# Attention blocks: first scores ahead of the last value products, the MLP's first norm and transposes inside the last attention tile, and a new layout of the shared area

### Which function is being tuned?

```python
def _sparse_attention(x, src, dst, wq, bq, wk, bk, wv, bv, wo, bo):
    q = (x @ wq + bq).reshape(N, H, Dh) * Dh ** (-0.5)
    k = (x @ wk + bk).reshape(N, H, Dh)
    v = (x @ wv + bv).reshape(N, H, Dh)
    scores = jnp.einsum('ehd,ehd->eh', q[src], k[dst])
    smax = jax.ops.segment_max(scores, src, num_segments=N)
    ex = jnp.exp(scores - smax[src])
    denom = jax.ops.segment_sum(ex, src, num_segments=N)
    attn = ex / denom[src]
    out = jax.ops.segment_sum(attn[:, :, None] * v[dst], src, num_segments=N)
    return out.reshape(N, D) @ wo + bo
...
for i in range(4):
    y = _cond_layer_norm(x, cond, s1_w[i], s1_b[i], b1_w[i], b1_b[i])
    y = _sparse_attention(y, src, dst, wq[i], bq[i], wk[i], bk[i], wv[i], bv[i], wo[i], bo[i])
    x = x + y
    y = _cond_layer_norm(x, cond, s2_w[i], s2_b[i], b2_w[i], b2_b[i])   # (x-mean)*rstd * (1+cond@s2) + cond@b2
    y = jax.nn.relu(y @ m_w1[i] + m_b1[i]) @ m_w2[i] + m_b2[i]
    x = x + y
```

### What does the change do?

The area is laid out anew (wk before wq; log counts and probabilities of a buffer side by side), and the loads of the log counts wait for the last K or Q product in place of the last V product. The first score product is put ahead of the last two V products, with its maximum on VectorE, its query parts and its exponent on ScalarE moved to match. The MLP's first pair is split in two steps on VectorE: statistics and normalisation run in the last attention tile before its second head, the modulation right after the last slot. ScalarE's split of the conditioning weights goes before that tile's first head. TensorE's first modulation of the MLP goes ahead of the last value product, its first transposes ahead of the last tile's attention transposes. TensorE waits for the last addition to x only before the MLP's second product.

```diff
@@ -1536,10 +1536,10 @@
         w = {n: sb(n, [128, KC, D]) for n in ("wo", "m_w1", "m_w2")}
 
         area = sb("area", [128, 3 * KC * D])
-        for n, name in enumerate(("wq", "wk", "wv")):
+        for n, name in enumerate(("wk", "wq", "wv")):
             w[name] = area[:, n * KC * D:(n + 1) * KC * D].rearrange("p (k d) -> p k d", d=D)
-        log_cur = area[0:P, 0:2 * NODES].rearrange("p (b n) -> p b n", b=2)
-        prob = area[0:P, 2 * NODES:4 * NODES].rearrange("p (b n) -> p b n", b=2)
+        log_and_prob = area[0:P, 0:4 * NODES].rearrange("p (b c n) -> p b c n", b=2, c=2)
+        log_cur, prob = log_and_prob[:, :, 0, :], log_and_prob[:, :, 1, :]
         att = area[0:P, 4 * NODES:4 * NODES + 2 * D].rearrange("p (b n) -> p b n", b=2)
 
         cond_raw, cond_w = sb("cond_raw", [COND_ROWS, 2, D]), sb("cond_w", [COND_ROWS, 2, D], F32R)
@@ -1634,11 +1634,10 @@
                 sp.wait_ge(st["m", "bias"], H + c0)
                 sp.dma_start(rows["m_b2"][:, :], a["L1_gnn_m_b2"][bass.ds(blk, 1), :].broadcast_to([P, D])).then_inc(w_in["mlp"], 16)
                 load_cond("cond2", blk, 2 * blk + 1, w_in["cond_m"])
-                sp.wait_ge(s_V, H + c0 + NT)
-                sp.sem_inc(gate_sp, 1)
                 with sp.Fori(0, PAIRS) as i:
                     for u in range(2):
-
+                        sp.wait_ge(s_Q if u else s_K, H + c0 + NT)
+                        sp.sem_inc(gate_sp, 1)
                         sp.wait_ge(s_max, H + HEADS * (c0 + 2 * i + u - 1))
                         sp.dma_start(log_cur[:, u, :], keep.log_dram[bass.ds(2 * i + u, 1), :, :].rearrange("t p d -> p (t d)")).then_inc(log_in[u], 16)
 
@@ -1719,12 +1718,6 @@
                                                  bias=cols[:, 1, head:head + 1])
                         ins.then_inc(s_Kh, 1)
 
-                with act.Fori(0, PAIRS - 1) as i:
-                    back(i, lambda: conds(i + 1))
-                    turned_a(i + 1)
-                back(PAIRS - 1, lambda: None)
-
-
                 def queries(i, u):
                     act.wait_ge(s_S, H + HEADS * (c0 + 2 * i + u - 1))
                     act.activation(q_parts[:, u, 0, :, :], QT[:, :, at(2 * i + u, P)], ACT.Copy).then_inc(s_qh, 1)
@@ -1735,9 +1728,11 @@
                     act.activation(prob[:, h % 2, :], prob[:, h % 2, :], ACT.Exp, bias=neg[:, h % 2, :],
                                    accum_out=den[:, h % 2, :]).then_inc(s_P, 1)
 
-                def slots(i, first, last):
+                def slots(i, first, last, before_last=None):
                     for u in range(2):
                         for h in range(HEADS):
+                            if before_last and u == 1 and h == 0:
+                                before_last()
                             c = c0 + 2 * i + u
                             q = HEADS * c + h
                             more = not (last and u == 1 and h == HEADS - 1)
@@ -1757,20 +1752,27 @@
                     act.wait_ge(s_aT, H + c)
                     act.activation(attT, rest[:, 0:KC * P].rearrange("p (k m) -> p k m", k=KC), ACT.Copy).then_inc(s_aTe, 1)
 
+                with act.Fori(0, PAIRS - 1) as i:
+                    back(i, lambda: conds(i + 1))
+                    turned_a(i + 1)
+                act.wait_ge(s_Qe, H + c0 + 2)
+                queries(0, 0)
+                back(PAIRS - 1, lambda: None)
+
+                conds_m, turned_m = front("m", c0), turn("m", s_h, c0)
+
+                def ahead_of_mlp():
+                    split_cond("m", blk, H + c0 + NT)
+                    conds_m(0)
+
+                exponent(0, 0, 0)
                 act.wait_ge(s_Qe, H + c0 + NT)
-                queries(0, 0)
-                exponent(0, 0, 0)
                 slots(0, True, False)
                 with act.Fori(1, PAIRS - 1) as i:
                     slots(i, False, False)
-                slots(PAIRS - 1, False, True)
+                slots(PAIRS - 1, False, True, ahead_of_mlp)
+                turned_m(0)
                 turn_att(c0 + NT)
-
-
-                split_cond("m", blk, H + c0 + NT)
-                conds, turned_m = front("m", c0), turn("m", s_h, c0)
-                conds(0)
-                turned_m(0)
 
                 def back_m(i, ahead):
                     ahead()
@@ -1783,7 +1785,7 @@
                         ins.then_inc(s_he, 1)
 
                 with act.Fori(0, PAIRS - 1) as i:
-                    back_m(i, lambda: conds(i + 1))
+                    back_m(i, lambda: conds_m(i + 1))
                     turned_m(i + 1)
                 back_m(PAIRS - 1, lambda: None)
 
@@ -1838,16 +1840,13 @@
                     for half in range(2):
                         pe.wait_ge(s_Ke, H + c0 + 2 * i + half + 1)
                         halves(w["wq"], half, s_Q)
+                    if not more:
+                        scores(0, 0, 0)
                     for u in range(2):
                         pe.wait_ge(s_Ve, H + c0 + 2 * i + u - 1)
                         rows_of(zT, w["wv"], u, s_V)
                     if more:
                         transposes("a", c0, i + 1)
-
-                with pe.Fori(0, PAIRS - 1) as i:
-                    back(i, True)
-                back(PAIRS - 1, False)
-
 
                 def scores(i, u, h):
                     c = c0 + 2 * i + u
@@ -1859,6 +1858,10 @@
                             mm = pe.matmul(score[:, at0:at0 + n], q_parts[:, u, mine, h, :], KT[:, other, h, at0:at0 + n],
                                            start=(mine + other == 0), stop=(mine == 1))
                     mm.then_inc(s_S, 1)
+
+                with pe.Fori(0, PAIRS - 1) as i:
+                    back(i, True)
+                back(PAIRS - 1, False)
 
                 def slots(i, first, last):
                     for u in range(2):
@@ -1875,6 +1878,8 @@
                                     mm = pe.transpose(turned[:, b, t * P:(t + 1) * P], prob[:, h % 2, (t0 + t) * P:(t0 + t + 1) * P],
                                                       keep.ident[0:P, 0:P])
                                 mm.then_inc(s_PT, 1)
+                            if first and u == 0 and h == 0:
+                                pe.wait_ge(s_Ve, H + c0 + NT)
                             if h == 2 and not (first and u == 0):
                                 turn_att(c, 1 - u)
                             if h == 3 and not (first and u == 0):
@@ -1905,24 +1910,20 @@
                     mm.then_inc(s_wo, 1)
 
                 pe.wait_ge(w_in["wo"], 32 * blk + 32)
-                pe.wait_ge(s_Ke, H + c0 + NT)
                 pe.wait_ge(s_Qe, H + c0 + NT)
-                pe.wait_ge(s_Ve, H + c0 + NT)
-                scores(0, 0, 0)
                 slots(0, True, False)
                 with pe.Fori(1, PAIRS - 1) as i:
                     slots(i, False, False)
                 slots(PAIRS - 1, False, True)
+                pe.wait_ge(s_cw, H + 2 * blk + 2)
+                pe.wait_ge(w_in["mlp"], 48 * blk + 48)
+                pe.wait_ge(s_e[0], H + HEADS * (c0 + NT))
+                modulation("m", c0, 0)
                 values(HEADS * (c0 + NT) - 1, HEADS - 1)
+                transposes("m", c0, 0)
                 turn_att(c0 + NT, 1)
                 project(c0 + NT)
 
-
-                pe.wait_ge(s_cw, H + 2 * blk + 2)
-                pe.wait_ge(w_in["mlp"], 48 * blk + 48)
-                pe.wait_ge(s_x, H + c0 + NT)
-                modulation("m", c0, 0)
-                transposes("m", c0, 0)
 
                 def back_m(i, more):
                     if more:
@@ -1934,6 +1935,7 @@
                     if more:
                         transposes("m", c0, i + 1)
                     pe.wait_ge(s_he, H + c0 + 2 * i + 2)
+                    pe.wait_ge(s_x, H + c0 + NT)
                     for u in range(2):
                         pe.wait_ge(s_x2, H + c0 + 2 * i + u - 1)
                         rows_of(hT, w["m_w2"], u, s_m2)
@@ -1951,7 +1953,7 @@
 
                 S = lambda n: st[kind, n]
 
-                def stage(i):
+                def prepare(i):
                     for u in range(2):
                         c = c0 + 2 * i + u
                         dve.wait_ge(ready, ready_at(kind, c0, c))
@@ -1963,12 +1965,17 @@
                         dve.wait_ge(S("T"), H + c - 1)
                         dve.tensor_scalar(z[:, u, :], X[:, at(2 * i + u, D)], mv[:, u, 0:1], rstd[:, u, :],
                                           ALU.subtract, ALU.mult).then_inc(S("z"), 1)
+
+                def modulate(i):
+                    for u in range(2):
+                        c = c0 + 2 * i + u
                         dve.wait_ge(S("C"), H + c + 1)
                         dve.wait_ge(S("z"), H + c + 1)
                         dve.scalar_tensor_tensor(z[:, u, :], bank[0:P, 2 * u, :], 1.0, z[:, u, :], ALU.add, ALU.mult).then_inc(S("m1"), 1)
                         dve.wait_ge(S("m1"), H + c + 1)
```

(43 more changed lines are left out.)

### Where does the old version spend its time?

The page is one execution under the profiler, slowest core; times in us unless marked ns, Lnnn a source line. Parts: engine busy times, 40 slices in busy tenths (PEclk is TensorE's granted clock), DMA queues, the critical chain, the costliest instruction groups (busy, mean ns, idle before and its releaser), DMA issues. The chain is left out here.

```text
span 4045.9 us, 51250 instructions
## 1 busy us (share of the span) xinstructions
PE 3293.6 (81%) x15980; PEld 2252.2 (56%) x15981; DVE 1887.3 (47%) x3615; ACT 1215.3 (30%) x1542; POOL 1004.3 (25%) x965
## 2 busy tenths in 40 slices
PE   5679999999986665720999988999899989999753
PEld 2245545444476323400678766886678856787522
DVE  2135545545475253554446533664346534455412
ACT  1146666565501221212123211332113311232210
POOL 0176666656100223431100111001110011000122
PEclk9889999999997767855999999999999999999867
DMA  2155544544101014433000100001000010000035
GB/s 79 61 142 127 128 121 112 126 106 125 29 0 31 23 45 130 119 96 134 1 32 25 56 26 12 27 25 49 26 19 29 15 53 22 31 25 32 21 104 158
DMA packets 164253, 255.20 MB, mean 63 GB/s; under 512 B 71530, under 2 KB 85132, under 8 KB 164145
## 3 DMA queue, kind: packets, MB, share of 16 engines
q0 software_dynamic: 90880, 106.08, 10.2%
q1 hardware_dynamic: 55247, 124.91, 9.3%
q10 hardware_dynamic: 18018, 22.83, 2.4%
HBM read 204.46 MB, written 48.87 MB: 63 GB/s over the span
## 5 line engine op out<-in xcount | busy, mean ns | idle before, releaser
L517 PE MATMUL p_B<-w,hid 128*125 128x512 f32 x1280 | 562.1, 592 | 0.9 <-DVE pre L575 0.9
L1735 ACT ACTIVATE b_area<-b_area,b_neg 125x1250 f32<-125x1250 f32 x160 | 214.1, 1338 | 662.5 <-DVE b_neg L2029 662.5
L517 PEld LDWEIGHTS p_B<-w,hid 128*125 128x125 f32 x1280 | 240.0, 188 | 294.6 <-issue 291.6
L1890 PE MATMUL b_bank<-self_in,b_probT 125*125 125x128 f32 x3200 | 376.3, 273 | 2.4 <-DVE b_area L2062 2.4
L1890 PEld LDWEIGHTS b_bank<-self_in,b_probT 125*125 125x125 f32 x3200 | 364.9, 188 | 20.5 <-issue 20.5
L1859 PE MATMUL b_bank<-b_KT,b_q_parts 128*125 128x512 f32 (+1 forms) x1440 | 321.1, 368 | 30.4 <-DVE b_top L2026 26.0
L2026 DVE CUSTOM_DVE_ANT_0 b_area<-b_bank,b_area 125x1250 f32<-125x1250 f32 x160 | 233.6, 1460 | 240.1 <-PE b_bank L1859 211.8
L1814 PE MATMUL b_bank<-b_zT,b_area 128*128 128x250 f32 x1280 | 283.0, 382 | 4.9 <-ACT b_zT L1694 4.9
L1859 PEld LDWEIGHTS b_bank<-b_KT,b_q_parts 128*125 128x125 f32 x1440 | 236.2, 191 | 73.9 <-DVE b_top L2026 28.0
L1673 POOL TENSOR_TENSOR b_q_parts<-agg,b_q_parts 128x500 fp32r<-128x500 f32 x40 | 46.4, 1159 | 903.4 <-ACT b_q_parts L1730 903.4
L1814 PEld LDWEIGHTS b_bank<-b_zT,b_area 128*128 128x128 f32 x1280 | 249.1, 195 | 37.4 <-issue 5.8
(11 more groups left out here) (325 smaller groups left out, 5407.0 us busy)
## 6 DMA issues: line engine op xcount, KB each, us to landing
b_area<-log_counts SPq DMA_DIRECT2D x40, 610.4 KB
f_w<-in_L_ffn_w ACTq DMA_DIRECT2D x24, 512.0 KB
f_rows<-expert_rows SPq DMA_DIRECT2D x27, 392.0 KB
expert_results<-f_result SPq DMA_DIRECT2D x27, 392.0 KB
attr<-in_attr_T ACTq DMA_DIRECT2D x78, 125.0 KB, 5.6
expert_rows<-no_rows SPq DMA_DIRECT2D x40, 206.0 KB
b_m_w<-in_L_gnn_m_w SPq DMA_DIRECT2D x8, 1024.0 KB
log_counts<-log_pairs SPq DMA_DIRECT2D x10, 610.4 KB
```

The costliest lines, as they stand in the source:

```text
L517: mm = pe.matmul(pB[:, j % BANKS, :], hid[:, 1 - u, k, j * P:(j + 1) * P], w2[:, k, :], start=(k == 0), stop=(k == KC - 1))
L1735: act.activation(prob[:, h % 2, :], prob[:, h % 2, :], ACT.Exp, bias=neg[:, h % 2, :], accum_out=den[:, h % 2, :]).then_inc(s_P, 1)
L1890: mm = pe.matmul(att_sum[:, h * DH:(h + 1) * DH], probT[:, h % 2, t, :], V[:, t * D + h * DH:t * D + (h + 1) * DH], start=(t == 0), stop=( ...
```

### How fast was the old version?

| | |
|---|---|
| runs | 4049.55, 4053.4, 4057.82 us |
| profiled execution | 4047.53 us, span 4045.9 us |
| mean granted TensorE clock | 0.902 |
| TensorE busy | 3293.6 us (81%) |
| VectorE busy | 1887.3 us (47%) |
| ScalarE busy | 1215.3 us (30%) |
| GpSimd busy | 1004.3 us (25%) |
| attention slots of block 1, 2064 to 2280 us: TensorE busy | 216.00 of 216.00 us, clock 1.00 |
| entry to the attention, 2044 to 2060 us: TensorE busy | 9.40 of 16.00 us, clock 0.79 |
| exit to the MLP, 2290 to 2307 us: TensorE busy | 8.78 of 17.00 us, clock 0.77 |

### Faster or slower?

Run time went down by 1.5%.

The kernel takes 3993.2 us, the median of 4 runs (3989.63 to 3997.45), against 4053.72 us before (4 runs); the ratio is 0.9851, with a 95% interval of 0.9834 to 0.9868. So 60.5 us went.

What follows compares the result with a forecast made beforehand. Two short chains were taken to hold TensorE at each attention block's ends, with it busy without a gap between them. Gains of about 9 us (entry) and net 6 (exit), times four, make 60 us: 3993 us, range 3974 to 4015.

Steps and rivals of the forecast that it cites:

- Entry: Start of each attention block: second score product directly follows the value products; 9.3 us less, less 2.0, plus about 1.5.
- win 1.5 us back: Second score product at a block's entry: about 1.5 us gained because TensorE hasn't idled ahead of it.
- Exit: End of each attention block: second modulation directly follows the output product, which comes some 1.7 us later; 9.2 us gained.
- The norm in the last tile: Last attention tile: 5.0 us of split and norm against VectorE's 1.5 to 2.5 us to spare; TensorE about 3 us late.
- a gap of 1 us: Old kernel's exit: 1 us or so subtracted as a gap from the span to the second normalisation's end, giving 5.0 us.
- Nothing else moves.: Whole kernel: apart from the attention blocks' entry and exit gains, 4 x (9 + 6) = 60 us, no time changes.
- The strongest way to slower: Attention stage, some 1,900 us: TensorE granted a 4% lower clock, costing 76 us, ending near 4070; chance of slower 0.02.

### Why was the prediction right, and where its steps missed?

The forecast was 3993 us and 3993.2 was measured. The main cause of the gain is that TensorE waits less at the two seams of an attention block. At the entry its wait of 6.23 us for the log counts and the maximum behind them is gone, worth 9.4 us a block with the work that now runs beside products. At the exit the second modulation comes 3.1 us behind the output product and not 14.6, since the norm, modulation and transposes of the MLP's first pair are done by then; less what this costs in the last tile and the MLP it is worth 5.2 us a block. This times four is 58.3 us. Without the changes at the exit the kernel took 4018.3 us, without those at the entry 4029.4, against 4051.1 for the kernel before, and over the four blocks the two gains add up (34.9 and 21.8 us, where the whole change has 57.4).

- **Entry, forecast at about 9 us a block.** It measured 9.38 us. The larger part is the load of the log counts, which the new layout lets start ahead of the last value products (at 2026.76, 15 us before they end; 0.5 us behind their end before): with layout and early loads alone the entry was 5.4 us shorter and the kernel took 4030.0 us against 4051.1; with the first score moved too it was 9.38 us shorter and the kernel took 4018.3. The second score product was forecast to win 1.5 us back as TensorE doesn't idle ahead of it. After 6.23 us of idle it took 3.52 us, at a granted clock of 0.51 over the stretch, and now it takes 2.30, so it is 1.2 us; the transposes behind it, 1.25 us for 1.87, add 0.6. In the kernel before (start and end of the stretch, length, busy time and instructions of PE, PEld, DVE, ACT and POOL, granted clock, DMA share, GB/s), the stretch around that product and the one behind the second modulation both stand at the lower level, 1.2 GHz:

```profile
2050.00:2056.00 6.00, 3.60 (x11) 3.01 (x12) 1.62 (x3) 1.43 (x2) 0.00 (x0) 0.51 0.25 103
...
2305.60:2309.00 3.40, 3.39 (x8) 2.75 (x9) 2.55 (x5) 0.07 (x1) 1.94 (x3) 0.50 0.30 116
```

- **Exit, forecast at 9.2 us up to the second modulation.** This was the 10.9 us that lay between the end of the output product and the second modulation, less 1.7 us by which the output product comes later. In the mean of the four blocks the second modulation comes 11.5 us sooner behind the output product (3.14 us for 14.59 in block 1), and the output product 2.0 us later behind the tile's last exponent (2.5 in blocks 1 and 2, 1.2 and 1.5 in the others): 9.5 us, so this step was right. From there to the first relu eviction it is another 1.5 us less (4.90 for 6.48 in block 1), because the second modulation and the products behind it now run at full clock; this term was left out. The sum is 11.0 us. The same view of the changed kernel, over the output product and what follows:

```profile
2286.00:2294.00 8.00, 7.99 (x29) 5.53 (x30) 3.49 (x9) 0.34 (x2) 1.45 (x3) 1.00 0.99 360
```

  The Trainium skill, "TensorE: Matmul & The Clock Gate", section "What's actually happening", has the array at one of two clocks, 1.2 and 2.4 GHz; the trace agrees, with 0.50 in the first stretch after the pause and 1.00 without one.
- **The norm in the last tile, forecast to cost about 3 us.** The forecast took 5.0 us of VectorE's work, less the 1.5 to 2.5 us that VectorE has to spare in a head step. This is the term that was mis-sized: it cost 4.84 us a block. With the same work right behind the last head step the last tile was back at its 18.3 us (18.34), so this work is the cause. It holds VectorE for 5.98 us, and there were 1.31 us to spare: the exponent behind it comes 4.61 us late, and the tile's last one another 0.1 to 0.35. Three things were missed. The first is the spare time, which is the wait ahead of the maximum in the kernel before (the first row here). The other rows are the norm in that kernel: what the forecast took for a gap of 1 us were the first tile's two modulating operations, and they kept the second normalisation out of most of GpSimd's addition:

```profile
2271.07 1.46 DVE L2026 CUSTOM_DVE_ANT_0 b_area<-b_bank,b_area 125x1250 f32<-125x1250 f32 x1 [1.31 <-PE b_bank L1859]
...
2299.65 0.69 DVE L1968 SCALAR_TENSOR_TENSOR b_z<-b_bank,b_z 125x512 f32<-125x512 f32 x1
2299.93 1.26 POOL L1665 TENSOR_TENSOR xn<-xn,b_m_b_rows 125x512 f32 x1
2300.38 0.69 DVE L1970 TENSOR_TENSOR b_z<-b_z,b_bank 125x512 f32<-125x512 f32 x1
2300.98 0.54 DVE L1964 TENSOR_SCALAR b_z<-xn,b_mv,b_rstd 125x512 f32<-125x512 f32 x1
```

  The second is that without these two operations between them the second normalisation takes 1.47 us in this tile, and up to 1.59 elsewhere, not 0.55, since GpSimd's addition of the bias rows begins with it. With GpSimd held back until both normalisations were done, each took 0.55 us, that exponent came 3.69 us late and not 4.61, the last tile lost 3.1 us and not 4.84, and the kernel took 3978.6 us. In the changed kernel the second normalisation of the last tile ends at 2263.27, 0.28 us after GpSimd's addition ended at 2262.99, and so it is with all 40 second normalisations of the run. The Trainium skill, "SBUF — State Buffer", section "Who interferes with whom", says that a VectorE operation in a two-port mode, which tensor_scalar can enter, and a GpSimd operation contend for a pair of ports that one of them holds for its whole instruction while the other is blocked; the trace agrees, with those 0.28 us. The section gives the pair to whoever issues first; in 4 of the 40 the normalisation starts 0.03 us ahead of the addition by the trace, and is still the one that takes 1.58 us. The third is that the score product behind the pause runs at the lower clock, 3.53 us for 1.97:

```profile
2264.50:2268.00 3.50, 3.30 (x9) 2.71 (x10) 2.09 (x8) 1.70 (x3) 0.23 (x1) 0.50 0.00 0
```

  With the exit changed alone, two blocks had that product at 2.27 us behind the same pause, and there the last tile lost 3.7 us and not 4.8.
- **"Nothing else moves."** This failed: the MLP became 0.94 us a block longer. Its norms have the same collision, and the transposes of each later pair wait for them: from pair to pair the first relu eviction comes 0.1 to 0.3 us later than before. With GpSimd held back it was 65.39 us again, as before the change.
- **The strongest way to slower, a lower granted clock over the whole stage.** It did not happen: the heads' stretch of 201.5 us a block did not change by more than 0.02 us, and the clock's mean rose from 0.902 to 0.907.

So the total was met because the errors cancelled, and that is luck: 0.4 us too little for the entry, 1.8 too little for the exit, against 1.8 too little for the last tile's loss and 0.94 for the MLP's. The stretches give 58.3 us and the two recorded executions 57.9, so the last 2 us or so of the 60.5 between the medians lie within the spread of the runs. The place of the norm in the last tile is worth about half of the exit's net gain: its 6.0 us cost 4.84 us in the last tile and 7.6 us right behind it, where the kernel took 4011.5 us. Of the net 5.2 us a block 2.8 come from the place, and 2.5 from the new order of TensorE's, VectorE's and ScalarE's work at the exit; how these three share in that was not measured.

### What carries over to other kernels?

When a buffer reuses the memory of a weight, lay it over the weight that is read first, and let the load wait for that weight's last product alone: here this took 5.4 us out of every block. Work that is put into a stage whose engine has 1.3 us to spare per step costs most of its length (4.84 of 6.0 us here), and can pay all the same, if it costs more elsewhere (7.6 us here); count with it the pause's price in TensorE's clock, and look at what a third engine starts when two operations that had others between them come to stand side by side.

### What did the runs show of the hardware?

- A VectorE normalisation of 125x512 (SBUF to SBUF, two scalars) beside a GpSimd addition of the same size that starts within 0.2 us of it takes 1.39 to 1.59 us and not 0.55. Where it began 0.21 us before the addition ended it took 0.54 us. The modulating operations, which read one operand from PSUM, are not slowed by the same addition: 0.69 us at 2312.01, with GpSimd adding from 2311.57 to 2312.84.
- Behind a pause of 3.16 us TensorE's next score product took 3.27 to 3.53 us (1.97 at full clock) in the changed kernel, but 2.26 or 2.27 in two of four blocks with the exit half alone; behind one of 2.23 us it took 2.55 to 2.68, and behind one of 1.94 us 2.01.
